# Attention units written out, row maxima by halves of the queries, causal pieces of 384 and 128 columns in one bank

## The chip, the cores and the metric

The kernel runs on one core of a Trainium2 chip. The metric is the device time in microseconds of one launch; of several runs the median counts. Before the change it is 2156.62 us (three runs, 2148.72 to 2158.24).

## The reference, cut to what matters

The program is a stack of two layers on x of 4 x 1024 x 128: a state-space scan, a gated mixture of experts, an attention with a relative position bias, and an attention under a causal mask with a second mixture of experts, each between layer norms and gates. The change touches the two attentions only. Both have 16 heads of 8 channels over 1024 tokens in 4 batches:

```python
att = jnp.einsum('bhqd,bhkd->bhqk', q, k) * (1.0 / math.sqrt(HS))
att = att + compute_bias(rel_emb, t, t)
att = jax.nn.softmax(att, axis=-1)
o = jnp.einsum('bhqk,bhkd->bhqd', att, v)
...
scores = jnp.einsum('bhqd,bhkd->bhqk', q, k)
causal = jnp.tril(jnp.ones((s, s), bool))
scores = jnp.where(causal, scores, neg)
attn = jax.nn.softmax(scores, axis=-1)
ctx = jnp.einsum('bhqk,bhkd->bhqd', attn, v)
```

## The kernel before, in words

`attend` does one attention; it is called with `a.causal` false for the first (tiles named `ba_`, BA below) and true for the second (`ca_`, CA). The work is cut into units: one batch b and one group g of four heads, 16 units. Queries and keys lie in `qop` and `kop` as three bfloat16 parts of each value, 48 rows per head, two heads one above the other in the partitions (a pair), so the two matmuls of a pair use different rows of the array.

In every unit there are three kinds of work:

- **Top turns** (line 1078, with the mask matmuls of line 1088 in CA): for a pair of heads, a tile of 128 queries and up to 512 keys PE writes scores with the queries on the partitions into one of two double banks, and DVE takes the row maxima (line 1178). When all turns of a unit are done, DVE joins the two key halves (line 1183), PE transposes the 128 x 32 maxima (line 1071), DVE writes them negated as bfloat16 (`negm`, line 1175), and SP sends four transfers (`largest`, line 1016), one a head, into row 48 of `qop`. `kop` holds ones there, so the score matmul subtracts the maximum by itself.
- **Score pairs** (line 1104): with the keys on the partitions and up to 512 queries in the free dimension, two matmuls of 49 rows, one for each head of a pair, into two of three banks. ACT takes the exponent from the bank into the ring (line 1215). A **piece** is a key tile i with a half of the queries; it has four heads, so two pairs: a pair is a **step** here. In CA a piece has only the queries from key tile i on, and it is 512, 384, 256 or 128 wide; a unit has 12 of them, in BA 16.
- **Value turns** (line 1123): two pieces later (`LAG`), the weights of a piece times the values, four heads in four column groups, into one bank that collects a half of the queries; ACT copies the half to `osb` (line 1200), and SP stores a unit's outputs after the second half (line 1023). GpSimd multiplies the ring's near keys with the bias (line 1262, BA) or clears the triangle (line 1255, CA) before that.

The order of PE is written out by hand: `run` goes through the pieces, and for each step issues the score pair, the top turns that `plan_tops` has set there, and one part of a value turn. The top turns are those of the unit after; the plan has them end `AHEAD` = 0.17 of a unit before the unit's end, and puts the transpose `GAP` = 3 steps after the last turn. The first unit's turns all stand before its first score.

The units are run by `units`: unit 0, then a loop over the batches whose body is four units, then the last three. Each engine has this loop for itself. SP's queue in a unit is: the 12 loads of the operands of the unit after next (line 833), `largest` of the next unit, and the store of this one, each behind its wait.

Of the kernel before, what the change touches and what calls it, by code (L numbers as in the profile page):

```python
# [14 lines left out]
BF16 = mybir.dt.bfloat16  # L15
# [5 lines left out]
P = 128  # L21
# [815 lines left out]
def attend(nc, k, a):  # L837
# [4 lines left out]

    causal, tag = a.causal, a.tag + "at_"
    RING = 16
    LAG = 2
    NV = 1 if causal else 3
    NBANK = 3
    AHEAD = 0.17
    GAP = 3

    def pieces():  # L860

        order = ([0, 1, 2, 3, 4, 5, 6, 7],) * 2 if causal else ([1, 5, 2, 6, 0, 7, 3, 4], [3, 0, 6, 1, 5, 2, 7, 4])
        out = []
        for half in range(2):
            for i in order[half]:
                q0, q1 = half * CH, (half + 1) * CH
                if causal:
                    q0 = max(q0, i * P)  # L870
                if q0 < q1:
                    out.append((i, half, q0, q1))
        return out
# [4 lines left out]
    NPAIR = HG // 2  # L878
    last_of = {half: max(n for n, p in enumerate(PIECES) if p[1] == half) for half in range(2)}
    first_of = {half: min(n for n, p in enumerate(PIECES) if p[1] == half) for half in range(2)}  # L880

    def near(n):

        i, half, q0, q1 = PIECES[n]
# [3 lines left out]
    def segments(n):  # L888

        i, half, q0, q1 = PIECES[n]  # L890
        if causal:
            return [(0, q0, q1)]
        cuts = [(2, q0, min(q1, (i - 1) * P)), (0, max(q0, (i - 1) * P), min(q1, (i + 2) * P)), (1, max(q0, (i + 2) * P), q1)]
        return [s for s in cuts if s[1] < s[2]]

    def value_parts(n):

        segs = segments(n)
        if len(segs) == 1 and segs[0][2] - segs[0][1] > P:
            var, s0, s1 = segs[0]  # L900
            mid = s0 + (s1 - s0) // P // 2 * P
            segs = [(var, s0, mid), (var, mid, s1)]
        return segs[:(len(segs) + 1) // 2], segs[(len(segs) + 1) // 2:]

    TILES = [0, 7, 1, 6, 2, 5, 3, 4]

    def top_keys(i):
        return (i + 1) * P if causal else L

    TURNS = [(pair, i, k0, min(top_keys(i), k0 + CH)) for pair in range(NPAIR) for i in TILES  # L910
             for k0 in range(0, top_keys(i), CH)]
    NT_ = len(TURNS)
    NA_ = NT_ + 1
    NQ_ = NP_ * NPAIR

    def plan_tops():

        a = [2 * (k1 - k0) + 150 for pair, i, k0, k1 in TURNS]  # L920
        b = [p[3] - p[2] + 64 for p in PIECES for _ in range(NPAIR)]
        ends = [sum(a[:n + 1]) / sum(a) - AHEAD for n in range(NT_)]
        out = [[] for _ in b]

        def turn_at(x):
            return min(t for t in range(len(b)) if sum(b[:t + 1]) >= x * sum(b) - 1e-6)

        for n, x in enumerate(ends):
            if x > 0:
                out[turn_at(x)].append((0, n))  # L930
        last = turn_at(ends[-1]) + GAP
        out[last].append((0, NT_))
        for n, x in enumerate(ends):
            if x <= 0:
                out[max(last, turn_at(1 + x))].append((1, n))
        return out

    NEARS = [n for n in range(NP_) if (PIECES[n][2] == PIECES[n][0] * P if causal else near(n))]

    with ExitStack() as c:  # L940
# [7 lines left out]
        top = sb("top", [P, 2, HG, TB])  # L948
        negm = sb("negm", [HG * TB, P], BF16)
# [7 lines left out]
        mrow = [sem(f"mrow{g}") for g in range(NG)]  # L957
        stored = sem("stored")
# [5 lines left out]
        A_BANK, B_BANK, O_BANK = 0, 4, 7  # L964

        def place(j):
            return 64 * (j % 2), j // 2


        def unit(b, g):  # L970
            return b * NG + g

        def after(b, g):
            return (b, g + 1) if g < NG - 1 else (b + 1, 0)

        def before(b, g):
            return (b, g - 1) if g else (b - 1, NG - 1)
# [12 lines left out]
        def is_first(b, g):  # L990
            return isinstance(b, int) and b == 0 and g == 0

        def is_last(b, g):
            return isinstance(b, int) and b == B - 1 and g == NG - 1

        def bank_of(g, t):
            return (g * NB_ + t) % NBANK

        def bank_free(g, t):

            if t >= NBANK:
                return t - NBANK + 1
            last = (g - 1) % NG
            return max(x + 1 - NB_ for x in range(NB_) if bank_of(last, x) == bank_of(g, t) and x + 1 - NB_ <= 0)

        first = projection(nc, k, a)
        with nc.Block() as block:
            @block.sync
            def _(sp):
                first.sync(sp)  # L1010

                def largest(b, g):
                    sp.wait_ge(a_read, (unit(b, g) + 1) * NA_)
                    for j in range(HG):
                        base, pair = place(j)
                        sp.dma_start(qop[base + ROWS:base + ROWS + 1, g, pair, :],
                                     negm[j * TB:(j + 1) * TB, :]).then_inc(mrow[g], 16)

                def store(b, g):
                    u = unit(b, g)  # L1020
                    sp.wait_ge(o_copied, 2 * (u + 1))
                    for j in range(HG):
                        sp.dma_start(a.o[b, g * HG + j, :, :], osb[32 * j:32 * j + VA, :]).then_inc(stored, 16)

                def invert():

                    sp.wait_ge(pv_done, (unit(B - 1, NG - 2) + 1) * NP_)
                    sp.wait_ge(stored, unit(B - 1, 0) * HG * 16)
# [6 lines left out]
                def step(b, g):  # L1035


                    far = after(*after(b, g))
                    if not (isinstance(far[0], int) and far[0] == B):
                        if not is_first(b, g):  # L1040
                            sp.wait_ge(pv_done, unit(b, g) * NP_ - LAG)
                        load_operands(sp, k, a, *far)
                    if not is_last(b, g):
                        largest(*after(b, g))
                    else:
                        invert()
                    store(b, g)

                load_operands(sp, k, a, 0, 1)
                largest(0, 0)  # L1050
                units(sp, step)
                sp.wait_ge(stored, B * NG * HG * 16)
# [3 lines left out]
            def _(pe):  # L1056
                first.tensor(pe)

                def top_turn(b, g, n):


                    turn = unit(b, g) * NA_ + n
                    slot = A_BANK + 2 * ((g * NA_ + n) % 2)
                    if n == 0:
                        pe.wait_ge(loads[g], (b + 1) * NLOAD)

                    if not (isinstance(turn, int) and turn < 2):
                        pe.wait_ge(a_read, turn - 1)
                    if n == NT_:
                        pe.wait_ge(joined, unit(b, g) + 1)  # L1070
                        nc.tensor.transpose(k.ps[0:HG * TB, slot, 0:P], top[:, 0, :, :].rearrange("p j i -> p (j i)"),
                                            k.cst[:, C_ID:C_ID + P]).then_inc(a_filled, 1)
                        return
                    pair, i, k0, k1 = TURNS[n]
                    diag = causal and k0 <= i * P < k1
                    for x in range(2):
                        rows = slice(64 * x, 64 * x + ROWS)
                        ins = nc.tensor.matmul(k.ps[:, slot + x, 0:k1 - k0], qop[rows, g, pair, i * P:(i + 1) * P],  # L1078
# [5 lines left out]
                def add_mask(slot, at):  # L1084
                    for part in range(2):
                        for x in range(2):
                            rows = slice(64 * x, 64 * x + 64)
                            ins = nc.tensor.matmul(k.ps[:, slot + x, at:at + P], k.half[rows, part, 0, :], k.half[rows, part, 1, :],
# [3 lines left out]
                def score_pair(b, g, n, pair):  # L1092
                    i, half, q0, q1 = PIECES[n]
                    u = unit(b, g)
# [4 lines left out]
                    if not is_first(b, g) or t + 1 >= NBANK:  # L1099
# [999 lines left out]
```

## Time and profile before

| | |
|---|---|
| runs | 2156.62 us median (2148.72 to 2158.24) |
| profiled execution | 2163.23 us, its span 2161.4 us |
| mean granted clock of TensorE | 0.880 |
| PE, DVE, ACT, POOL busy | 1726.3, 1528.8, 1183.4, 845.2 us |
| BA, first score matmul to last copy | 552.7 to 1223.9 us |
| CA, first score matmul to last copy | 1348.65 to 1831.3 us |

The page gives the busy time of each engine over the whole span and the costliest groups of instructions. A view by stretches gives the same for any part of the span, with the granted clock (1.00 is the upper level, 2.4 GHz; 0.50 the lower, 1.2 GHz). The timeline has the instructions in order; like ones in a row stand as one line with their count, and the time that an engine stood idle before one stands in brackets behind it, with the instruction that ended it. PE's spans are modelled at their ends: two matmuls of a pair show as 0.39 us while the next starts 0.23 us after the first. SP's rows are the issue of transfers, not their data.

### The profile page before, as it was taken

What the parts mean: (1) busy time and instruction counts of PE and PEld (TensorE: products, weight loads), DVE (VectorE), ACT (ScalarE), POOL (GpSimd) and SP (SyncE); (2) the same over time, 40 slices, a digit from 0 to 9 for tenths busy, and PEclk for the clock granted to TensorE, in tenths of its full rate; (3) what the DMA queues carried; (4) which work ended last, traced back from release to release, by engine and by line L of the source; (5) the groups of instructions that cost most, each with busy time, mean ns of one, the idle gap of its engine ahead of it and who ended that gap; (6) DMA issues with size and microseconds to landing.
All of it is one profiled execution on the core that took longest, in us unless ns stands there. A gap on an engine that the chain in (4) does not pass through costs nothing. (4 is left out here: it accounts for less than half of the span.)

```text
span 2161.4 us, 44387 instructions
## 1 busy us (share of the span) xinstructions
PE 1726.3 (80%) x14756; PEld 776.0 (36%) x14756; DVE 1528.8 (71%) x2661; ACT 1183.4 (55%) x2278; POOL 845.2 (39%) x1066
## 2 busy tenths in 40 slices
PE   5799999987899989989998536988988887600992
PEld 2666666652122222222222223333333332500772
DVE  4768888878899989989897177776777772570224
ACT  3222222232689878878888533676676776300332
POOL 1100000024477777777777533121111221156354
PEclk8799999997799999999999867898899997555996
DMA  2193000004001001001100315111111110401444
GB/s 77 60 138 78 0 0 0 0 12 140 15 21 35 19 20 37 19 20 27 28 19 5 79 26 154 27 37 24 33 37 37 35 24 14 126 33 55 124 138 139
DMA packets 93747, 103.32 MB, mean 48 GB/s; under 512 B 27137, under 2 KB 61649, under 8 KB 93041
## 3 DMA queue, kind: packets, MB, share of 16 engines
q1 hardware_dynamic: 89456, 92.33, 17.6%
q0 software_dynamic: 4096, 8.43, 1.1%
q8 instruction: 119, 1.95, 0.4%
q14 instruction: 76, 0.61, 0.1%
HBM read 63.65 MB, written 36.80 MB: 46 GB/s over the span
## 5 line engine op out<-in xcount | busy, mean ns | idle before, releaser
L1178 DVE TENSOR_REDUCE ba_at_top<-ps 128x2 f32<-128x1024 f32 x512 | 592.8, 1219 | 36.3 <-PE ps L1078 30.9
L1215 ACT ACTIVATE ba_at_ring<-ps 128x512 f32<-128x512 f32 x1024 | 556.6, 596 | 98.2 <-PE ps L1104 86.3
L1262 POOL TENSOR_TENSOR ba_at_ring<-ba_at_ring,rb_near 128x256 f32<-128x256 f32 (+2 forms) x640 | 480.0, 783 | 199.0 <-ACT ba_at_ring L1215 198.6
L1178 DVE TENSOR_REDUCE ca_at_top<-ps 128x2 f32<-128x1024 f32 (+3 forms) x384 | 352.7, 955 | 86.3 <-PE ps L1078 42.5
L1215 ACT ACTIVATE ca_at_ring<-ps 128x512 f32<-128x512 f32 (+3 forms) x768 | 335.5, 490 | 132.0 <-PE ps L1104 123.1
L1078 PE MATMUL ps<-kop,qop 48*128 48x512 bf16 (+3 forms) x1792 | 345.4, 386 | 65.4 <-DVE ba_at_top L1178 31.1
L1104 PE MATMUL ps<-qop,kop 49*128 49x512 bf16 (+3 forms) x1792 | 343.7, 380 | 60.5 <-DMA qop<-ca_at_negm 14.3
L1123 PE MATMUL ps<-ba_at_ring,ba_at_low 128*32 128x256 f32 (+2 forms) x4096 | 339.4, 405 | 18.1 <-ACT ba_at_osb L1200 15.6
L1104 PEld LDWEIGHTS ps<-qop,kop 49*128 49x128 bf16 x1792 | 86.7, 93 | 442.0 <-ACT ba_at_ring L1215 245.7
L1255 POOL TENSOR_SCALAR_AFFINE_SELECT ca_at_ring<-ca_at_ring 128x512 f32<-128x512 f32 x128 | 81.3, 636 | 417.5 <-ACT ca_at_ring L1215 417.5
L520 ACT ACTIVATE gm_sg<-ps,gm_bias 128x512 f32<-128x512 f32 x128 | 88.0, 687 | 236.3 <-PE ps L460 236.3
L1123 PE MATMUL ps<-ca_at_ring,ca_at_low 128*32 128x256 f32 (+1 forms) x2816 | 210.0, 373 | 7.7 <-ACT ca_at_osb L1200 6.5
L604 DVE SCALAR_TENSOR_TENSOR gm_y<-ps,gm_w,gm_y 128x128 f32 (+1 forms) x512 | 143.9, 343 | 31.0 <-DVE gm_bef L377 16.8
L1123 PEld LDWEIGHTS ps<-ba_at_ring,ba_at_low 128*32 128x32 f32 x4096 | 82.6, 109 | 210.8 <-issue 144.7
L466 PEld LDWEIGHTS ps<-gm_w,gm_hc 128*128 128x128 f32 x1024 | 135.1, 193 | 62.6 <-issue 48.4
L652 POOL TENSOR_TENSOR gm_gated<-gm_y,row 128x512 f32 x8 | 10.1, 1267 | 350.6 <-DVE gm_y L604 350.6
L1078 PEld LDWEIGHTS ps<-kop,qop 48*128 48x128 bf16 x1792 | 90.1, 95 | 144.6 <-DVE ca_at_top L1178 62.1
L466 PE MATMUL ps<-gm_w,gm_hc 128*128 128x128 f32 x1024 | 136.0, 276 | 0.7 <-DVE gm_hc L592 0.7
L459 PE MATMUL ps<-hT,gm_w 128*128 (+1 forms) x256 | 134.1, 606 | 0.0
L460 PE MATMUL ps<-hT,gm_w 128*128 (+1 forms) x256 | 132.4, 599 | 0.0
L592 DVE SCALAR_TENSOR_TENSOR gm_hc<-ps,gm_bias,gm_sg 128x512 f32<-128x512 f32 x128 | 95.5, 746 | 44.2 <-ACT gm_sg L520 43.5
L1711 POOL DMA_INDIRECT expert_rows_out<-ex_eo,ex_to x64 | 61.3, 958 | 76.0 <-DVE ex_eo L1860 61.1
(316 smaller groups left out, 1696.3 us busy)
## 6 DMA issues: line engine op xcount, KB each, us to landing
cs_fc<-in_fc_w SPq DMA_DIRECT2D x32, 256.0 KB, 2.8
qk_parts<-ba_at_ring SPq DMA_DIRECT2D x24, 256.0 KB, 3.6
qop<-qk_parts SPq DMA_DIRECT2D x64, 96.0 KB
kop<-qk_parts SPq DMA_DIRECT2D x64, 96.0 KB
qk_parts<-ca_at_ring SPq DMA_DIRECT2D x24, 256.0 KB, 3.6
ex_xi<-expert_rows_in SPq DMA_DIRECT2D x16, 258.0 KB, 3.1
expert_rows_in<-gm_zero SPq DMA_DIRECT2D x1, 4096.0 KB
expert_rows_out<-gm_zero SPq DMA_DIRECT2D x1, 4096.0 KB
```

The costliest lines, as they stand in the source:

```text
L459: nc.tensor.matmul(k.ps[:, A + e % 2, :], w1[:, e, :], k.hT[:, tok], start=True, stop=True)
L460: nc.tensor.matmul(k.ps[:, C + e % 2, :], w3[:, e, :], k.hT[:, tok], start=True, stop=True).then_inc(up, 1)
L466: ins = nc.tensor.matmul(k.ps[:, O + e % 2, j * P:(j + 1) * P], hc[:, e % 2, j * P:(j + 1) * P], w2[:, e, :], start=True, stop=True)
L520: nc.scalar.activation(sg[:, e % 2, :], k.ps[:, A + e % 2, :], ACT.Silu, bias=bias[:, 0, e:e + 1]).then_inc(silu, 1)
L592: nc.vector.scalar_tensor_tensor(hc[:, e % 2, :], k.ps[:, C + e % 2, :], bias[:, 1, e:e + 1], sg[:, e % 2, :], ALU.add, ALU.mult).then_inc ...
L604: ins = nc.vector.scalar_tensor_tensor(yt, k.ps[:, O + e % 2, j * P:(j + 1) * P], w[:, t, e], yt, ALU.mult, ALU.add)
L1078: ins = nc.tensor.matmul(k.ps[:, slot + x, 0:k1 - k0], qop[rows, g, pair, i * P:(i + 1) * P], kop[rows, g, pair, k0:k1], start=True, stop= ...
L1104: ins = nc.tensor.matmul(k.ps[:, bank[x], 0:q1 - q0], kop[rows, g, pair, i * P:(i + 1) * P], qop[rows, g, pair, q0:q1], start=True, stop=True)
L1123: ins = nc.tensor.matmul(k.ps[32 * j:32 * j + 32, O_BANK, s0 - half * CH:s1 - half * CH], vs[:, g % 2, var, i, j, :], ring[:, (n % (RING / ...
L1178: nc.vector.tensor_reduce(top[:, k0 // CH, 2 * pair:2 * pair + 2, i], k.ps[:, slot:slot + 2, 0:k1 - k0], AX.X, ALU.max).then_inc(a_read, 1)
L1215: nc.scalar.activation(ring[:, t % RING, 0:q1 - q0], k.ps[:, B_BANK + bank_of(g, t), 0:q1 - q0], ACT.Exp).then_inc(exped, 1)
L1262: ins = nc.gpsimd.tensor_tensor(w, w, a.near[:, g * HG + j, lo - (i - 1) * P:hi - (i - 1) * P], ALU.mult)
```

## The change

- The loop over the batches is gone: all 16 units are written out on each engine, and waits are on constants.
- The top turns go by halves of the queries: turns of tiles 0 to 3, then 4 to 7. Each half has its own join, transpose (now 128 x 16), negation, row transfers (half as long) and semaphore. The transpose comes after two more turns in the list. Only half 0 of unit 0 stands ahead of the first score.
- A new plan spreads all turns of all units over all steps: unit u's turns begin `lead` of a unit before it, 0.7 in BA (AHEAD 0.2) and 1.0 in CA (AHEAD 0.28).
- In CA the pieces of 384 and of 128 columns of a half share a bank (two pairs of matmuls side by side) and one exponent, 512 wide: 10 pieces a unit and 40 exponents instead of 48. The ring's slots run on from unit to unit.
- SP issues the loads of the unit after next at the start of a unit, ahead of its other transfers, and stores each half of the outputs by itself.

```diff
     RING = 16
+    RP = RING // HG
     LAG = 2
...
-    AHEAD = 0.17
-    GAP = 3
+    AHEAD = 0.28 if causal else 0.2
+    NU = B * NG
...
         out = []
         for half in range(2):
...
+            q1 = (half + 1) * CH
+            for i in range(HB * half + 1):
+                out.append((half, [(i, half * CH, q1, 0)]))
+            i = HB * half
+            out.append((half, [(i + 1, (i + 1) * P, q1, 0), (i + 3, (i + 3) * P, q1, 3 * P)]))
+            out.append((half, [(i + 2, (i + 2) * P, q1, 0)]))
         return out
...
-    TILES = [0, 7, 1, 6, 2, 5, 3, 4]
+    TILES = ([0, 1, 2, 3], [4, 5, 6, 7])
...
+        for u in range(NU):
+            for half in range(2):
+                for t in turns_of(half):
+                    push((u, half, t))
+                due.append([2, (u, half, None)])
+        out.extend(d[1] for d in due)
         return out
...
+        begin1 = sum(step[:first_of[1] * NPAIR]) / sum(step)
+        lead = max(sum(cost[:n0]) / sum(cost), 1 - begin1) + AHEAD
...
+                when = u - lead + sum(cost[:n]) / sum(cost)
...
-        def units(eng, one):
-
-
-            one(0, 0)
-            with eng.Fori(0, B - 1) as b:
-                for g in range(1, NG):
-                    one(b, g)
-                one(b + 1, 0)
-            for g in range(1, NG):
-                one(B - 1, g)
...
+                load(1)
+                largest(0, 0)
+
+                for s in range(NU * NQ_ + (LAG + 1) * NPAIR):
+                    u, n = s // NQ_, s % NQ_ // NPAIR
+                    if s % NQ_ == 0 and u + 2 < NU:
+                        load(u + 2)
+                    for x in (STEPS[s] if s < len(STEPS) else ()):
+                        if ITEMS[x][2] is None:
+                            largest(*ITEMS[x][:2])
+                    if s % NPAIR == 0 and n == LAG and u:
+                        store(u - 1, 1)
+                    if s % NPAIR == 0 and n == last_of[0] + 1 + LAG:
+                        store(u, 0)
...
-                    if t == 0:
-                        pe.wait_ge(mrow[g], (b + 1) * HG * 16)
...
+                    if n == first_of[half] and pair == 0:
+                        pe.wait_ge(mrow[g][half], (b + 1) * HG * 16)
+
+                    if u * NB_ + t + 1 >= NBANK:
+                        pe.wait_ge(exped, u * NB_ + t + 2 - NBANK)
+                    for i, q0, q1, at in segs:
+                        for s in range(2):
+                            rows = slice(64 * s, 64 * s + ROWS + 1)
+                            ins = nc.tensor.matmul(k.ps[:, B_BANK + bank_of(u, t + s), at:at + q1 - q0],
+                                                   kop[rows, g, pair, i * P:(i + 1) * P], qop[rows, g, pair, q0:q1],
+                                                   start=True, stop=True)
                     ins.then_inc(b_filled, 1)
...
+                for x in range(turned_at[0, 0] + 1):
+                    top_turn(x)
+
+                for u in range(NU):
                     for n in range(NP_):
...
                         for pair in range(NPAIR):
-                            score_pair(b, g, n, pair)
...
+                            score_pair(u, n, pair)
+                            for x in STEPS[u * NQ_ + n * NPAIR + pair]:
+                                top_turn(x)
+                            if owner >= 0 and value_parts(vn)[pair]:
+                                value_turn(owner, vn, pair)
```

The rows below are the programs' orders, of before and of the change apart. `L1078`/`L1101` are top turns, `L1088`/`L1111` the mask, `L1071`/`L1089` the transpose, `L1104`/`L1127` score matmuls, `L1123`/`L1146` value matmuls.

PE at the start of BA, before (the rows go from the end of the projection to the first steps):

```order
L747 MATMUL ps<-rb_near,cst 128x512 x2
L1078 MATMUL ps<-kop,qop 128x512 x64
L1071 MATMUL ps<-cst,ba_at_top 32x128
L1078 MATMUL ps<-kop,qop 128x512 x10
L1104 MATMUL ps<-qop,kop 128x512 x2
```

And PE in BA's unit 0 with the change, from the last top turns ahead of it, and further down from the step before that with many turns:

```order
L1101 MATMUL ps<-kop,qop 128x512 x36
L1089 MATMUL ps<-cst,ba_at_top 16x128
L1127 MATMUL ps<-qop,kop 128x512 x2
L1101 MATMUL ps<-kop,qop 128x512 x2
L1127 MATMUL ps<-qop,kop 128x512 x6
L1101 MATMUL ps<-kop,qop 128x512 x2
```

```order
L1146 MATMUL ps<-ba_at_ring,ba_at_low 32x256 x4
L1127 MATMUL ps<-qop,kop 128x512 x2
L1101 MATMUL ps<-kop,qop 128x512 x26
L1089 MATMUL ps<-cst,ba_at_top 16x128
L1146 MATMUL ps<-ba_at_ring,ba_at_low 32x256 x4
L1127 MATMUL ps<-qop,kop 128x512 x2
```

The first transpose comes after 18 turns (36 matmuls) instead of 32 turns, and 13 turns with the second transpose stand in one step of unit 0.

SP in CA between two units, before (a unit's store, then loads; the ISA rows set registers):

```order
L1023 DMA head_sums<-ca_at_osb 9x1024
L1041 ISA
L833 ISA
L833 DMA qop<-qk_parts 24x2x1024
L833 ISA
L833 DMA qop<-qk_parts 16x2x1024
```

With the change, from the last of the 12 loads at a unit's start to the first of the next:

```order
L833 DMA kop<-qk_parts 24x2x1024
L833 DMA kop<-qk_parts 16x2x1024
L833 DMA kop<-qk_parts 8x2x1024
L1028 DMA qop<-ca_at_negm 1x4x128 x4
L1035 DMA head_sums<-ca_at_osb 9x512 x4
L1028 DMA qop<-ca_at_negm 1x4x128 x4
L1035 DMA head_sums<-ca_at_osb 9x512 x4
L833 DMA qop<-qk_parts 24x2x1024
```

The first row transfer behind the loads is that of the unit's own half 1; the loads stood behind the store of the unit before.

## Rows read from the trace of the kernel before

**Rows 1.** Busy time by stretch: BA, CA, and CA at a loop jump.

```profile
core 0: us, PE busy (x) PEld busy (x) DVE busy (x) ACT busy (x) POOL busy (x), PEclk, DMA share, GB/s
806.00:848.00 42.00, 39.15 (x409) 11.16 (x407) 39.85 (x37) 37.01 (x69) 32.57 (x45) 1.00 0.10 24
1410.00:1440.00 30.00, 26.52 (x361) 10.32 (x355) 23.84 (x28) 21.99 (x52) 5.63 (x10) 1.00 0.14 33
1500.00:1530.00 30.00, 26.81 (x246) 8.90 (x250) 17.32 (x18) 17.00 (x37) 2.94 (x5) 0.60 0.14 33
```

**Rows 2.** Timeline of DVE, one unit of BA: start, us, instruction, idle before.

```profile
803.46 0.28 DVE L1175 TENSOR_SCALAR ba_at_negm<-ps 32x128 bf16<-32x128 f32 x1 [1.43 <-PE ps L1071]
803.79 30.08 DVE L1178 TENSOR_REDUCE ba_at_top<-ps 128x2 f32<-128x1024 f32 x26
834.08 7.25 DVE L1178 TENSOR_REDUCE ba_at_top<-ps 128x2 f32<-128x1024 f32 x6 [0.22 <-PE ps L1078]
841.37 0.71 DVE L1183 TENSOR_TENSOR ba_at_top<-ba_at_top 128x32 f32<-128x32 f32 x1
843.52 0.28 DVE L1175 TENSOR_SCALAR ba_at_negm<-ps 32x128 bf16<-32x128 f32 x1 [1.43 <-PE ps L1071]
```

**Rows 3.** Timeline of DVE in CA, the negation.

```profile
1562.46 0.28 DVE L1175 TENSOR_SCALAR ca_at_negm<-ps 32x128 bf16<-32x128 f32 x1 [1.98 <-PE ps L1071]
```

**Rows 4.** Timeline of all engines, CA outside the loop: transfers and their waiter.

```profile
1740.74 2.71 SPq L1016 DMA_DIRECT2D qop<-ca_at_negm  x4
...
1744.56 0.39 PE L1104 MATMUL ps<-qop,kop 49*128 49x512 bf16 x2 [0.62 <-DMA qop<-ca_at_negm]
...
1751.50 1.09 SPq L833 DMA_DIRECT2D qop<-qk_parts  x3
...
1754.93 1.06 SPq L833 DMA_DIRECT2D kop<-qk_parts  x3
```

**Rows 5.** Timeline of PE after a jump back of the loop, BA.

```profile
766.69 0.39 PE L1104 MATMUL ps<-qop,kop 49*128 49x512 bf16 x2 [3.58 <-issue]
...
768.25 0.61 PE L1104 MATMUL ps<-qop,kop 49*128 49x512 bf16 x2
...
770.23 0.60 PE L1104 MATMUL ps<-qop,kop 49*128 49x512 bf16 x2
```

**Rows 6.** Timeline of PE, steady steps of BA.

```profile
808.22 0.39 PE L1104 MATMUL ps<-qop,kop 49*128 49x512 bf16 x2
...
809.39 0.39 PE L1104 MATMUL ps<-qop,kop 49*128 49x512 bf16 x2
```

**Rows 7.** Timeline of ACT, copies of second halves: BA units 0, 14; CA 0, 12 to 14.

```profile
604.30 0.59 ACT L1200 COPY ba_at_osb<-ps 128x512 f32<-128x512 f32 x1
...
1188.32 0.59 ACT L1200 COPY ba_at_osb<-ps 128x512 f32<-128x512 f32 x1
...
1388.77 0.59 ACT L1200 COPY ca_at_osb<-ps 128x512 f32<-128x512 f32 x1
...
1748.78 0.59 ACT L1200 COPY ca_at_osb<-ps 128x512 f32<-128x512 f32 x1
...
1776.99 0.59 ACT L1200 COPY ca_at_osb<-ps 128x512 f32<-128x512 f32 x1
...
1805.71 0.59 ACT L1200 COPY ca_at_osb<-ps 128x512 f32<-128x512 f32 x1
```

**Rows 8.** Timeline of PE, the first score matmuls of BA and of CA.

```profile
552.70 0.64 PE L1104 MATMUL ps<-qop,kop 49*128 49x512 bf16 x2
...
1348.65 0.61 PE L1104 MATMUL ps<-qop,kop 49*128 49x512 bf16 x2 [1.37 <-DMA qop<-ca_at_negm]
```

**Rows 9.** Timeline of ACT, last unit of BA, where no top turns are left.

```profile
1190.23 11.94 ACT L1215 ACTIVATE ba_at_ring<-ps 128x512 f32<-128x512 f32 x22 [0.32 <-PE ps L1104]
```

**Rows 10.** Costliest groups of the page: count, busy us, mean ns, idle before.

```profile
L1178 DVE TENSOR_REDUCE ca_at_top<-ps 128x2 f32<-128x1024 f32 (+3 forms) x384 | 352.7, 955 | 86.3 <-PE ps L1078 42.5
```

**Rows 11.** Timeline of PE in CA, a unit's first score of each half.

```profile
1566.65 0.39 PE L1104 MATMUL ps<-qop,kop 49*128 49x512 bf16 x2 [0.68 <-DMA qop<-ca_at_negm]
...
1574.80 0.39 PE L1104 MATMUL ps<-qop,kop 49*128 49x512 bf16 x2
```

**Rows 12.** DMA from 1560 to 1592 us in 40 slices: busy tenths.

```profile
DMA  0010000000000002353044542420000000000000
```

More of the change, by code:

```diff
@@ L907, in top_keys @@
+    if causal:
+        NEARS = [n for n in range(NP_) if any(q0 == i * P for i, q0, q1, at in PIECES[n][1])]
+    else:
+        NEARS = [n for n in range(NP_) if near(n)]
     def top_keys(i):
         return (i + 1) * P if causal else L
[L910 to L935, printed above, removed]
-        return out
@@ L938, in attend, with turns_of, turn_list, push @@
-    NEARS = [n for n in range(NP_) if (PIECES[n][2] == PIECES[n][0] * P if causal else near(n))]
+    TILES = ([0, 1, 2, 3], [4, 5, 6, 7])
+    def turns_of(half):
+        return [(pair, i, k0, min(top_keys(i), k0 + CH)) for pair in range(NPAIR) for i in TILES[half]
+                for k0 in range(0, top_keys(i), CH)]
+    def turn_list():
+        out, due = [], []
+        def push(item):
+            out.append(item)
+            for d in due:
+                d[0] -= 1
+            while due and due[0][0] <= 0:
+                out.append(due.pop(0)[1])
+        for u in range(NU):
[4 more added lines that the diff above has]
+        out.extend(d[1] for d in due)
+        return out
@@ L964, in attend, with where, slot_of, bank_of @@
         A_BANK, B_BANK, O_BANK = 0, 4, 7
[L966 to L977, printed above, removed]
-        def units(eng, one):
-            one(0, 0)
-            with eng.Fori(0, B - 1) as b:
-                for g in range(1, NG):
-                    one(b, g)
-                one(b + 1, 0)
-            for g in range(1, NG):
-                one(B - 1, g)
[L990 to L1004, printed above, removed]
+        JOINS = 1 if causal else 2
+        def where(u):
+            return u // NG, u % NG
+        def slot_of(x):
+            return A_BANK + 2 * (x % 2)
+        def bank_of(u, t):
+            return (u * NB_ + t) % NBANK
+        def ring_of(u, n):
+            return (u * NP_ + n) % RP
         first = projection(nc, k, a)
@@ L1033, in invert @@
                         sp.dma_start(weight_sums(a, e), few[:, e, :]).then_inc(few_out, 16)
[L1035 to L1045, printed above, removed]
-                        invert()
[L1047 to L1052, printed above, removed]
+                load(1)
[11 more added lines that the diff above has]
+                        store(u, 0)
+                    if s == (NU - 1) * NQ_ + (LAG + 1) * NPAIR:
+                        invert()
+                for half in range(2):
+                    sp.wait_ge(stored[half], NU * HG * 16)
                 sp.wait_ge(few_out, (B - 1) * 16)
@@ L1115, in value_turn @@
                             pe.wait_ge(vs_ready, u + 1)
-                        if n == first_of[half] and not (is_first(b, g) and half == 0):
+                        if n == first_of[half] and (u or half):
                             pe.wait_ge(o_copied, 2 * u + half)
@@ L1266, in _ @@
                 pool.wait_ge(vs_zero, 1)
-                values(0, 0)
-                units(pool, bias)
+                values(0)
+                for u in range(NU):
+                    for n in NEARS:
+                        if n == NEARS[len(NEARS) // 2]:
+                            next_values(u)
+                        if causal:
+                            select(u, n)
+                        else:
+                            weigh(u, n)
 def weight_sums(a, b):
```

318 lines of the change are left out of this document (164 added, 154 removed).

## The prediction

> **What bounds the kernel now.** I read the granted clock and busy tenths first, then the busy time per stretch, then the timelines of each engine inside one unit of attention. A unit is one batch of one group of four heads; BA (bidirectional) and CA (causal) have 16 each. The stretch table [rows 1] shows BA held by DVE: 39.85 of 42 us, beside 39.15 for PE and 37.01 for ACT. CA is held by PE: 26.52 of 30 us, with DVE at 23.84 and ACT at 21.99. No engine has much room, so what can go is waits, the start of each layer, and the loop.
>
> Four losses are to be seen. **First**, at the end of each unit DVE joins the maxima, then waits 1.43 us for the transpose in BA [rows 2] and 1.98 us in CA [rows 3], since the transpose is the next thing it needs; in CA, PE then waits for the negated maxima's rows, 0.62 us in the row shown [rows 4]. **Second**, the loop over the batches: at its jump back PE stands 3.58 us with the releaser "issue", and comes back at the lower clock, where one step (score, top, value) takes 770.23 - 768.25 = 1.98 us [rows 5] instead of 809.39 - 808.22 = 1.17 us [rows 6]. In CA the stretch at such a jump has a granted clock of 0.60, and 246 matmuls against 361 [rows 1]. **Third**, nothing but top work can run until all maxima of unit 0 are there. **Fourth**, ordinary coupling of three nearly full engines, which I leave as it is.
>
> **The change part by part.** I measure the units by ACT's copies of a unit's second half of outputs, which stand four steps into the next BA unit. In BA they go from 604.30 to 1188.32, 14 units of 41.7 us; in CA from 1388.77 to 1805.71, 14 units of 29.8 us [rows 7].
>
> *BA, start.* Only the first half's maxima come ahead: 18 turns and a transpose instead of 32 and one. A turn costs DVE 1.15 us: 26 in 30.08 us, the last of 1.22, so 28.86 / 25 [rows 2]. 14 x 1.15 = **-16 us**. The first score matmul is at 552.7 now [rows 8].
>
> *BA, unit 0.* The 14 turns of half 1 that were ahead of it now stand inside it, and the list puts 13 turns and the transpose into one step (the second place of the order rows). DVE takes 13 x 1.15 = 15 us for them, and score and value work is queued behind them on PE. Now unit 0 takes 604.30 - 552.7 = 51.6 us to its copy [rows 7, 8], 47 of it before unit 1. The new one: 11 steps with three turns among them, 1.08 us each by ACT's pace of 0.54 us an exponent (22 in 11.94 [rows 9]) at best and 1.98 us at the lower clock, the first four without value work, so 15; then 15; then 20 steps at 1.17 to 1.98, so 23 to 30. That is 53 to 60: **+11 us**, bounds +6 to +13.
>
> *BA, units.* DVE needs 32 x 1.154 = 36.9 us of turns, two joins of 0.71 instead of one, and two negations of 0.28 instead of one [rows 2]: 38.9 us. The wait of 1.43 us goes, because each transpose now comes two turns after the last of its half, and DVE has those two to do. With some 0.2 us for each half's restart (0.22 us in the row [rows 2]), 39.3 us. A unit between loop jumps and clock falls takes 843.52 - 803.46 = 40.06 us now [rows 2]; the mean of 41.7 has those too. 14 x (41.7 - 39.3) = **-34 us**; bounds 38.5 (the turns at 1.14) and 40.06 (the wait comes back elsewhere): -45 to -23. ACT's 64 exponents and two copies at 0.54 [rows 9] are 35.6 us and stay covered. The added join and negation, the doubled stores (eight of half the length) and row transfers lie on DVE and SP; SP works some 13 us a unit after it (4.5 + 2 x 2.7 + stores).
>
> *CA, start.* 10 turns instead of 24 ahead of the first score, at a mean of 0.955 us [rows 10]: 14 x 0.955 = **-13 us**. The first score is at 1348.65 now [rows 8].
>
> *CA, unit 0.* It must do those 14 turns before half 1 can start, and its step 6 waits for them and for the rows: 13.4 + two turns, transpose and negation (3) + 3.8 = 20 us; the 14 steps of half 1 at about 1.3 are 18, and six more us lead to the copy: 45 against 1388.77 - 1348.65 = 40 [rows 7, 8]. **+5 us**, bounds +2 to +10.
>
> *CA, units.* The last units are outside the loop and go at 1776.99 - 1748.78 = 28.2 us [rows 7] already: so much the written-out form is worth, 1.6 us a unit, without the rest of the change. From there: the wait of 0.62 us for rows of half 0 goes, since these are now 13 steps early [rows 4]. The pieces of 384 and 128 columns share one bank and one exponent, so 40 exponents a unit instead of 48; the matmuls' columns stay the same, and ACT is not the bound, so I count 0.6 us for the handshakes between PE and ACT that go, no more. 28.2 - 1.2 = 27.0, **14 x 2.8 = -39 us**. The floor is PE's busy share: 28.2 x 26.52 / 30 = 24.9 us [rows 1]; the upper bound is 28.2. So -68 to -22.
>
> *The step to watch.* SP now issues the 12 operand loads of unit u+2 at a unit's start, ahead of the rows of half 1's maxima (the third place of the order rows). Written out, 12 loads take from 1751.50 to 1755.99, 4.5 us [rows 4]. Rows go from first issue to PE's release in 1744.56 - 1740.74 = 3.8 us [rows 4]. So half 1 may start 8.3 us into the unit. PE reached it 1574.80 - 1566.65 = 8.15 us after the unit's start [rows 11], with about as much top work as the new first six steps. I take a wait of 0 to 0.3 us, inside the 27.0. The slices of DMA are busy to 1581.6, some 1.5 us after the last load issue at 1580.08 [rows 12], so rows behind a load could also come 1.5 us later: a wait of 1.7 us. The Trainium skill, "DMA: Bandwidth & Descriptors", section "Two DMAs through the same engine are not ordered", says that within one queue of one engine descriptors start in order. By it the rows start after the loads' data, and the sum would be 14 x 1.7 = 24 us worse; no run here shows a short transfer right behind a load.
>
> *Nothing* for the last units (no top work in them, as now), and nothing for the rest of the program, which is the same text. Written-out code is longer, but the units outside the loop run without "issue" waits of the size of the jump's.
>
> **Sum.** BA -16 + 11 - 34 = -39; CA -13 + 5 - 39 = -47; together -86 us. The profiled execution took 2163.2 us, 0.3% over the median of 2156.6; I take 86 off both, and forecast **2071 us** for the median.
>
> **The rivals.**
> 1. *Slower: the load ahead of half 1's rows.* PE stands at step 6 of each CA unit, and what counts is whether its clock falls after that. A wait of 1.7 us alone gives 2071 + 24 = 2095. With the price of a jump (the stretch with clock 0.60 did 115 of 361 matmuls less: 9.6 us [rows 1]), it is 14 x 9.6 = 134 more: 2205, slower. It turns into a loss at 86 / 14 = 6.1 us a unit. For it: the queue order. Against it: the loads have nearly the time they need, and waits of 0.6 us for rows leave the clock at 1.00 [rows 1, 4].
> 2. *The waits only change places.* The three engines are so full that the removed waits come back in the next step (slots, banks, copies): BA units 40.06 + 0.9 for clock falls = 41, CA units 28.2. Then BA -16 + 11 - 10 and CA -13 + 5 - 22, together -45: 2112. For it: ACT, PE and DVE each wait on one another in steady steps already.
> 3. *Everything falls to the floor of the fullest engine.* BA 38.5 (-45), CA 25.5 (-60): -118 with the starts, 2039; with unit 0 at its lower bounds, 2031.
> 4. *No effect.* Written-out code stalls for its instructions as often as the loop did, and unit 0's burst eats the starts: 2157. Against it the straight units of CA, 28.2 us.
>
> **How the numbers follow.** Forecast 0.62 (2045 to 2095); rival 1 0.10, of which 0.04 slower than before; rival 2 0.13; rival 3 0.12; rival 4 0.03. The range 2025 to 2112 leaves out rival 4, most of rival 1's dear half and the edges of 2 and 3. About 0.5% (11 us) is what a measurement of this kernel can tell from no change: faster 0.62 + 0.06 + 0.13 + 0.12 = 0.93, same 0.03, slower 0.04.
>
> **What would show it.** BA: first score matmul near 537; a gap of ACT of some 14 us in unit 0; DVE's wait before the negation near nothing; copies 39.3 apart; joins twice as many at 0.7. CA: first score 13 us after the start less; copies 27 apart; no wait over 1 us on the maxima's rows. No "issue" wait over 3 us in either layer. I am wrong if BA copies stay over 40.5 apart (DVE was not the bound), if CA copies stay at 28 or more, or if PE waits there for the rows of half 1 by more than a microsecond.

## The result, and the profile after

| | before | after |
|---|---|---|
| median of 4 runs, us | 2155.48 | 2119.37 |
| lowest to highest, us | 2148.72 to 2158.24 | 2116.52 to 2122.09 |
| ratio, 95% interval | | 0.9837 (0.981 to 0.9864) |
| profiled execution, span, us | 2163.2, 2161.4 | 2120.14, 2118.4 |

The change saves 36 us where 86 were forecast; 2119 lies 7 us above the range, and next to the rival in which the waits only change places (2112). That nearness is in part luck: the rival had 10 us from the BA units, where 18 came, and its first and last units were 11 us too cheap. I cut the time at the same places as before: the first scores [rows 8] and ACT's copies of second halves [rows 7]. ACT's timeline of the kernel after, the copies of BA units 0, 14, 15 and of CA units 0 and 14:

```profile
601.41 0.59 ACT L1206 COPY ba_at_osb<-ps 128x512 f32<-128x512 f32 x1
...
1167.77 0.59 ACT L1206 COPY ba_at_osb<-ps 128x512 f32<-128x512 f32 x1
...
1206.85 0.59 ACT L1206 COPY ba_at_osb<-ps 128x512 f32<-128x512 f32 x1 [2.92 <-PE ps L1146]
...
1367.70 0.59 ACT L1206 COPY ca_at_osb<-ps 128x512 f32<-128x512 f32 x1
...
1765.27 0.59 ACT L1206 COPY ca_at_osb<-ps 128x512 f32<-128x512 f32 x1
```

PE's timeline, the first scores of BA and of CA:

```profile
535.33 0.61 PE L1127 MATMUL ps<-qop,kop 49*128 49x512 bf16 x2 [4.56 <-DMA qop<-ba_at_negm]
...
1316.80 0.61 PE L1127 MATMUL ps<-qop,kop 49*128 49x512 bf16 x2 [7.06 <-DMA qop<-ca_at_negm]
```

The terms, with those of the prediction beside them (the CA start counts from the first top turn, 1300.49 after; before, that, at 1320.37, was 28.3 us ahead of the first score):

| term, us | predicted | measured | from |
|---|---|---|---|
| BA start | -16 | -17.4 | 535.33 - 552.70 |
| BA unit 0 | +11 | +14.5 | 66.1 against 51.6 |
| 14 BA units | -34 | -17.7 | 40.45 against 41.72 each |
| last BA unit | 0 | +4.1 | 39.1 against 35.0 |
| CA start | -13 | -12.0 | 16.3 against 28.3 |
| CA unit 0 | +5 | +10.8 | 50.9 against 40.1 |
| 14 CA units | -39 | -19.4 | 28.40 against 29.78 each |
| last CA unit | 0 | -2.3 | 22.7 against 25.0 |

They sum to -39 of the 43 us by which the spans differ. Half of what was expected of the steady units is missing, 36 us, and 11 more went into the first and last units. The stretches that answer to [rows 1]; the second is where the loop jumped before, at a clock of 0.60:

```profile
852.00:892.45 40.45, 37.03 (x390) 9.91 (x386) 38.39 (x37) 35.49 (x66) 31.65 (x44) 1.00 0.11 25
...
1500.00:1530.00 30.00, 26.08 (x350) 10.27 (x346) 23.74 (x29) 22.17 (x46) 6.77 (x12) 1.00 0.15 33
```

DVE's timeline in a BA unit, as in [rows 2]:

```profile
866.11 5.94 DVE L1186 TENSOR_REDUCE ba_at_top<-ps 128x2 f32<-128x1024 f32 x5 [0.19 <-PE ps L1101]
872.09 0.97 DVE L1191 TENSOR_TENSOR ba_at_top<-ba_at_top 128x16 f32<-128x16 f32 x1
872.98 2.34 DVE L1186 TENSOR_REDUCE ba_at_top<-ps 128x2 f32<-128x1024 f32 x2
875.25 0.27 DVE L1183 TENSOR_SCALAR ba_at_negm<-ps 16x128 bf16<-16x128 f32 x1
875.81 10.46 DVE L1186 TENSOR_REDUCE ba_at_top<-ps 128x2 f32<-128x1024 f32 x9 [0.30 <-PE ps L1101]
887.16 5.75 DVE L1186 TENSOR_REDUCE ba_at_top<-ps 128x2 f32<-128x1024 f32 x5 [0.88 <-PE ps L1101]
892.94 0.17 DVE L1191 TENSOR_TENSOR ba_at_top<-ba_at_top 128x16 f32<-128x16 f32 x1
```

The negation no longer waits, as predicted: 1.43 us became nothing. But DVE now waits for PE's turns, 0.19, 0.30, 0.88 and (at 855.51) 0.39 us in this unit. PE's timeline shows where PE stood: on DVE ahead of a transpose, and on GpSimd's bias ahead of a value turn, which comes just before DVE's 0.88.

```profile
874.25 0.28 PE L1089 MATMUL ps<-cst,ba_at_top 128*16 128x128 f32 x1 [1.12 <-DVE ba_at_top L1186]
...
885.73 0.85 PE L1146 MATMUL ps<-ba_at_ring,ba_at_low 128*32 128x384 f32 x8 [0.83 <-POOL ba_at_ring L1265]
```

In CA the same, one wait of PE on DVE around each of the two transposes:

```profile
1502.99 0.29 PE L1101 MATMUL ps<-kop,qop 48*128 48x256 bf16 x2 [1.24 <-DVE ca_at_top L1186]
...
1514.02 0.28 PE L1089 MATMUL ps<-cst,ca_at_top 128*16 128x128 f32 x1 [0.98 <-DVE ca_at_top L1186]
```

So two questions: do these waits of PE cost time (theory A), or does something else set the pace (theory B), and how much of the gain is the loop alone (theory U)?

### The profile page after: what moved, and what is told of

It reads as the page before. It is cut to its first block and busy times, and to the rows that moved or that the text cites. A ratio compares the mean times of both kernels' runs of the same rounds, so it can differ in the third digit from the quotient of the medians.

```text
span 2118.4 us, 39953 instructions
## 1 busy us (share of the span) xinstructions
PE 1674.3 (79%) x14532; PEld 762.4 (36%) x14532; DVE 1538.3 (73%) x2709; ACT 1171.7 (55%) x2150; POOL 844.9 (40%) x1066
## 5 line engine op out<-in xcount | busy, mean ns | idle before, releaser
L1219 ACT ACTIVATE ca_at_ring<-ps 128x512 f32<-128x512 f32 (+1 forms) x640 | 319.9, 553 | 127.8 <-PE ps L1127 121.8
L1101 PE MATMUL ps<-kop,qop 48*128 48x512 bf16 (+3 forms) x1792 | 332.1, 370 | 64.4 <-DVE ca_at_top L1186 41.0
L1127 PE MATMUL ps<-qop,kop 49*128 49x512 bf16 (+3 forms) x1792 | 325.1, 371 | 30.9 <-DMA qop<-ca_at_negm 7.1
L1146 PE MATMUL ps<-ba_at_ring,ba_at_low 128*32 128x256 f32 (+2 forms) x4096 | 331.9, 397 | 20.6 <-POOL ba_at_ring L1265 14.7
L1127 PEld LDWEIGHTS ps<-qop,kop 49*128 49x128 bf16 x1792 | 83.1, 93 | 381.7 <-ACT ba_at_ring L1219 218.6
L1146 PE MATMUL ps<-ca_at_ring,ca_at_low 128*32 128x256 f32 (+2 forms) x2560 | 196.8, 381 | 8.4 <-issue 4.6
L1146 PEld LDWEIGHTS ps<-ba_at_ring,ba_at_low 128*32 128x32 f32 x4096 | 82.0, 108 | 211.4 <-issue 122.0
L1101 PEld LDWEIGHTS ps<-kop,qop 48*128 48x128 bf16 x1792 | 96.3, 95 | 127.0 <-issue 65.5
```

Source lines behind the costliest of these rows:

```text
L1101: ins = nc.tensor.matmul(k.ps[:, slot + s, 0:k1 - k0], qop[rows, g, pair, i * P:(i + 1) * P], kop[rows, g, pair, k0:k1], start=True, stop= ...
L1127: ins = nc.tensor.matmul(k.ps[:, B_BANK + bank_of(u, t + s), at:at + q1 - q0], kop[rows, g, pair, i * P:(i + 1) * P], qop[rows, g, pair, q ...
L1146: ins = nc.tensor.matmul(k.ps[32 * j:32 * j + 32, O_BANK, s0 - half * CH:s1 - half * CH], vs[:, u % 2, var, i, j, :], ring[:, ring_of(u, n ...
L1219: nc.scalar.activation(ring[:, ring_of(u, n) * HG + t % HG, 0:width(n)], k.ps[:, B_BANK + bank_of(u, t), 0:width(n)], ACT.Exp).then_inc(ex ...
```

## The experiments

"Against after" takes the kernel after's 2119.37 us. A ratio is to the kernel before on the same chip; on these chips the kernel before had medians of 2153.79 to 2159.34 us, so a few microseconds against after say little by themselves, and the units carry the reading. Units are means of 14, from the copies as above.

**1. The loop alone.** The kernel before, its units in straight code:

```diff
-            one(0, 0)
-            with eng.Fori(0, B - 1) as b:
-                for g in range(1, NG):
-                    one(b, g)
-                one(b + 1, 0)
-            for g in range(1, NG):
-                one(B - 1, g)
+            for b in range(B):
+                for g in range(NG):
+                    one(b, g)
```

> The kernel before with its units written out and nothing else changed. Theory U (most of the gain is the loop alone): the loop's jumps go, one per four units, and with them the low clock behind each; the causal units fall from 29.8 to about 28.2 us (what the written-out units took before) and the non-causal ones from 41.7 to about 41.0, so 9 x 1.6 + 9 x 0.7 = about 20 us, 2130 to 2140 us. Theory H (the halves and the shared banks carry the gain): under 8 us, above 2147 us.

Measured 2127.03 us, ratio 0.9873 (0.982 to 0.9926); CA units 28.23, BA units 40.87. Theory U holds, 3 us below its bracket: some 28 of the 36 us are the loop, and the intervals of this kernel and of the kernel after overlap. In CA the rest of the change gave the steady units nothing: 28.40. In BA it gave 0.4 us a unit, and the clock shows from where. Six microseconds before and behind a transpose of this run:

```profile
876.00:882.00 6.00, 4.80 (x48) 1.32 (x45) 4.39 (x6) 4.34 (x8) 5.12 (x7) 1.00 0.01 2
882.00:888.00 6.00, 5.94 (x52) 1.29 (x49) 5.31 (x6) 3.58 (x7) 3.57 (x5) 0.72 0.01 2
```

Behind PE's wait (0.88 us, at 881.53) the clock falls once in the unit; in the unit of the kernel after, shown above, it is 1.00 throughout. A unit of before with the clock up took 40.06 us [rows 2], less than 40.45. Outside the steady units, beside this run, the two starts save 29 us, and the two first units and BA's last one give 34 us back.

**2. The transpose one step later** on PE and SP:

```diff
-                at[x] = max(at[x], at[x - 1], 0)
+                at[x] = max(at[x] + (ITEMS[x][2] is None), at[x - 1], 0)
```

> The kernel after, each transpose one step later on the tensor and sync queues, with the same order of turns. Theory A (the transpose stands so close behind its turns that PE waits there, and PE's steps are the bound): the waits of 1.1 and 0.4 us in a non-causal unit and of 1.0 us in a causal one go; non-causal units 40.45 to about 39.2, causal 28.4 to about 27.4 us: -25 to -35 us against the kernel after, about 2090 us. Theory B (the wait is slack: VectorE's 37.9 us per unit and the hand-overs behind them set the pace, and another wait takes its place): within 6 us of the kernel after, 2113 to 2126 us.

Measured 2109.97 us, ratio 0.9794 (0.9763 to 0.9825), 9 us against after. CA units 27.44, BA units 40.45 as in the kernel after: A in CA, B in BA, so the time lies between the two brackets.

**3. The transpose one turn behind its half**, with the edit of run 2:

```diff
-                due.append([2, (u, half, None)])
+                due.append([1, (u, half, None)])
```

> The kernel after, each transpose put one turn behind its half's last turn in place of two, and one step later than that turn's step: in the non-causal part it stays in the same step but ahead of that step's turn. Theory A: PE then waits only for the last reduction and the join (until about 1 us less); half of the gain of the former run, 2098 to 2108 us. Theory B: within 6 us of the kernel after. A third way: VectorE now takes the negation ahead of one more reduction and waits for PE there, as it did before the change (1.4 us per unit): slower than the kernel after, 2125 to 2140 us.

Measured 2096.48 us, ratio 0.973 (0.9693 to 0.9767), 23 us against after, 2 us below theory A's bracket. ACT's copies, CA units 0 and 14, are 26.90 us a unit apart:

```profile
1368.80 0.59 ACT L1206 COPY ca_at_osb<-ps 128x512 f32<-128x512 f32 x1
...
1745.44 0.59 ACT L1206 COPY ca_at_osb<-ps 128x512 f32<-128x512 f32 x1
```

With the turns in the same halves and the same pieces, the place of two transposes is worth 1.5 us a CA unit in the mean and 1.2 in the usual one (28.17 to 26.95; the mean of the kernel after has one unit of 30.82 with a fall of the clock). The BA unit is 40.45 again. The third way (DVE waits) did not come.

**4. The pieces apart**, 12 in a CA unit:

```diff
-            out.append((half, [(i + 1, (i + 1) * P, q1, 0), (i + 3, (i + 3) * P, q1, 3 * P)]))
-            out.append((half, [(i + 2, (i + 2) * P, q1, 0)]))
+            for j in range(1, HB):
+                out.append((half, [(i + j, (i + j) * P, q1, 0)]))
```

> The kernel after with the causal pieces of 384 and 128 columns apart again: 12 pieces per unit, each with its own bank and exponent. The non-causal part doesn't change. If the shared bank is worth something: ScalarE's 8 more exponents of 128 columns per unit and two more hand-overs, about 0.6 us per causal unit, 10 us slower, about 2130 us. If the causal units are bound elsewhere: within 5 us, 2114 to 2124 us.

Measured 2193.5 us, ratio 1.0182 (1.0149 to 1.0215): slower than before, 74 us against after. Neither theory had that. A CA unit takes 33.0 us in the mean, and TensorE's clock falls in every one (0.74 to 0.94 by unit). In the stretches below, which lie in two units, it is mostly at the lower of its levels for 19 us:

```profile
1500.00:1503.00 3.00, 2.26 (x35) 1.08 (x31) 2.15 (x4) 2.17 (x4) 0.76 (x2) 1.00 0.38 107
...
1503.00:1515.00 12.00, 10.69 (x108) 4.16 (x110) 5.11 (x8) 5.16 (x15) 2.82 (x5) 0.57 0.27 48
...
1517.00:1524.00 7.00, 6.73 (x51) 1.86 (x51) 4.49 (x6) 3.91 (x8) 0.00 (x0) 0.51 0.06 11
```

Ahead of each fall PE waits for DVE around a transpose (0.56 and 0.54 us up to 1503.42; 0.35 and 0.79 up to 1516.93). The expectation of run 8 below takes these 19 us for one unit's; the two units' mean clocks of 0.87 and 0.80 say that it is less in each.

**8. Pieces apart, with the edits of run 3:**

> The causal pieces apart again, as in the run that cost 74 us, but with each transpose one turn behind its half, as in the best run so far. Theory C (what the apart pieces cost is mostly TensorE's clock, which fell to the lower level twice in each causal unit of that run, 0.57 and 0.51 granted over 19 of 33 us, behind PE's waits for VectorE): with those waits shorter the clock stays up and the causal unit is 27.0 to 28.5 us, 2098 to 2122 us. Theory X (the pieces apart cost by themselves, in exponents and hand-overs): the unit stays above 31 us, above 2150 us.

Measured 2148.46 us (10 runs, 2136.19 to 2156.23), ratio 0.9943 (0.9915 to 0.9971): neither bracket. The trace has both: from unit 2 to unit 7 the clock is 1.00 and the unit 28.55 us, later it falls in each unit (0.89 to 0.92) and most units take 30.69. Two units of this run, and behind them two of run 4:

```profile
1425.88:1454.43 28.55, 25.16 (x340) 9.95 (x338) 22.34 (x28) 21.73 (x52) 5.49 (x9) 1.00 0.16 35
1629.40:1660.09 30.69, 27.39 (x344) 10.58 (x338) 22.34 (x28) 21.73 (x52) 5.49 (x9) 0.89 0.15 34
...
1474.75:1507.04 32.29, 28.11 (x344) 10.68 (x339) 22.43 (x28) 21.69 (x51) 5.48 (x9) 0.87 0.16 32
1507.04:1541.27 34.23, 30.18 (x344) 10.61 (x339) 23.03 (x28) 21.70 (x52) 5.48 (x9) 0.80 0.13 27
```

For the same matmuls PE is busy 25.16 us at a clock of 1.00, 27.39 at 0.89, and 28.11 and 30.18 in run 4. So most of run 4's price is the clock and the waits ahead of its falls (theory C). Why the clock of run 8 begins to fall after unit 7, in the same order of work, stays open. At a clock of 1.00 the shared bank is worth 28.55 - 26.95 = 1.6 us a unit by itself, more than the 0.6 I gave it. Halves with the pieces apart (28.55) are no better than no halves (28.15 in a unit of run 1).

**5. The start smoothed:** some turns of half 1 of unit 0 ahead of the first scores, the rest spread.

```diff
+    HEAD = turned_at[0, 0] + 1 + (8 if causal else 6)
...
-        early = [x for x in range(len(at)) if at[x] < 0 and x > turned_at[0, 0]]
-        room = first_of[1] * NPAIR - 1
+        early = list(range(HEAD, turned_at[0, 1] + 1))
+        room = first_of[1] * NPAIR - (2 if causal else 4)
...
-                for x in range(turned_at[0, 0] + 1):
+                for x in range(HEAD):
```

> The kernel after with the start of each attention smoothed: 6 (non-causal) and 8 (causal) turns of unit 0's second half go ahead of the first scores, while the rows travel, and the rest of that half is spread evenly over the steps up to its transpose, in place of 13 and 19 items in one step. If the burst is what makes unit 0 long (theory S): non-causal unit 0 from 66.1 us (first score to its last copy) to about 52 to 56, causal from 50.9 to about 42 to 46, steady units unchanged: about -20 us against the kernel after, 2095 to 2105 us. Rival: VectorE has to do the same turns anyway and only the place of the wait changes: within 5 us, 2114 to 2124 us.

Measured 2101.34 us, ratio 0.9729 (0.9692 to 0.9765), 18 us against after. BA unit 0 took 584.53 - 537.40 = 47.1 us in place of 66.1, CA unit 0 42.6 in place of 50.9. Theory S holds. What the burst had cost shows in the timelines of DVE and of ACT in the kernel after: DVE stood idle for 4.53 us ahead of eleven reductions in a row, and then ACT for 15.04 us, while PE had nothing but turns to issue:

```profile
553.55 12.53 DVE L1186 TENSOR_REDUCE ba_at_top<-ps 128x2 f32<-128x1024 f32 x11 [4.53 <-PE ps L1101]
...
569.46 1.09 ACT L1219 ACTIVATE ba_at_ring<-ps 128x512 f32<-128x512 f32 x2 [15.04 <-PE ps L1127]
```

**6. Another order of BA's pieces:**

```diff
-            order = ([1, 5, 2, 6, 0, 7, 3, 4], [3, 0, 6, 1, 5, 2, 7, 4])
+            order = ([5, 1, 6, 2, 0, 7, 3, 4], [3, 0, 6, 1, 5, 2, 7, 4])
```

> The kernel after with pieces 0 and 1, and 2 and 3, of the non-causal first half swapped (keys 5, 1, 6, 2 in place of 1, 5, 2, 6), so that GpSimd no longer has three pieces of bias in a row at a unit's edge. Theory P (VectorE's work of 38.4 us plus the idle time that PE's other waits hand on to it make the 40.45 us): PE's wait of 0.83 us on GpSimd and VectorE's 0.9 us behind it go, the non-causal unit falls to about 39.6 us, -12 us against the kernel after, about 2107 us. Rival (the 40.45 us, the same in three orders of the transposes, have another cause): the unit stays at 40.4 to 40.5 us. The causal part doesn't change.

Measured 2113.51 us, ratio 0.9777 (0.9746 to 0.9808). BA units 40.00. PE's wait for GpSimd is gone, and DVE's waits for PE over 13 units fall from 23.0 to 14.2 us, 0.68 a unit; 0.45 of it reach the unit, half of what I expected. As the transposes stay in place, this and the next run point to DVE's chain as the pace of BA.

**7. Shorter reductions in BA:**

```diff
+                    k1 = k1 if causal else k1 - 128
                     nc.vector.tensor_reduce(top[:, k0 // CH, half, :, pair, i % HB], k.ps[:, slot:slot + 2, 0:k1 - k0],
```

> The kernel after with each non-causal reduction over 768 of its 1024 values: it leaves out a quarter of the keys of every row maximum. VectorE's work per non-causal unit falls by about 32 x 0.24 = 7 us, from 38.4 to about 31. If VectorE is the bound there: the unit falls to what PE and ScalarE allow, 32 steps of 1.11 us and their waits, about 37 to 38 us, and 14 units give -35 to -45 us, 2075 to 2085 us. If not: 40 us and more, 2110 to 2120 us.

Measured 2095.67 us, ratio 0.9693 (0.9653 to 0.9733), between the two brackets; BA units 38.82. The whole of BA from 640 to 1160 us:

```profile
640.00:1160.00 520.00, 491.29 (x5128) 131.80 (x5124) 414.68 (x469) 474.17 (x882) 419.09 (x574) 1.00 0.10 23
```

DVE's work falls to 414.68 / 520 x 38.82 = 31.0 us a unit, but the unit by 1.6 us only: the next limit seems to be PE, at 36.7 us with its waits on GpSimd and on ACT's copies (1.2 us). DVE is the pace, with little behind it.

**12. GpSimd's bias on one column:**

```diff
                     lo, hi = near(n)
+                    hi = lo + 1
```

> The kernel after with GpSimd's non-causal bias multiplied into one column of each near piece only: it leaves out the bias of the other columns. Theory L (VectorE's join of 0.97 us ends only when the GpSimd multiplication that runs at its start ends, in the kernel after 872.09 + 0.97 = 873.06 beside 873.02, and it stands on VectorE's path): both joins of a unit take about 0.2 us, PE's wait for GpSimd goes too, and the non-causal unit falls from 40.45 by 0.8 + 0.45 (what the other order gave) to about 39.2 us. Rival (the join's length is its own, or slack behind it takes it up): the unit stays at 40.0 us, as with the other order of the pieces.

Measured 2099.39 us, ratio 0.9735 (0.9654 to 0.9816). BA units 39.21, as theory L said. The edit takes PE's waits on GpSimd away too; run 6 gives 0.45 us of the 1.24 for those, and the rest is what the joins fell by (below). The join of half 0 in this run:

```profile
861.34 0.18 DVE L1191 TENSOR_TENSOR ba_at_top<-ba_at_top 128x16 f32<-128x16 f32 x1
```

**9. Loads behind the rows:**

```diff
-                    if s % NQ_ == 0 and u + 2 < NU:
-                        load(u + 2)
                     for x in (STEPS[s] if s < len(STEPS) else ()):
...
+                    if s % NQ_ == 3 and u + 2 < NU:
+                        load(u + 2)
```

> The kernel after with SyncE's loads of the unit after next issued at the unit's fourth step, behind the row transfers that are due by then, in place of the unit's first step. Rival 1 of the prediction (the loads ahead of the rows hold PE up in every unit): the causal unit falls by 0.3 us and more, at least 5 us against the kernel after. Against it (in the kernel after the rows are issued 1.9 us behind their transpose in a causal unit and still come in time): the units stay at 28.2 and 40.45 us, 2115 to 2124 us.

Measured 2121.26 us, ratio 0.9837 (0.9794 to 0.988); units 28.17 (two of 30.8) and 40.47. In the kernel after itself PE has no wait on row transfers in the steady units. Rival 1 is out.

**10. The edits of 3, 5 and 6 together:**

> The three edits that helped in one kernel: each transpose one turn behind its half (causal unit 28.2 to 26.95 us), the start smoothed (-23.6 us by the last copies of unit 0) and the other order of the non-causal pieces (40.45 to 40.0 us). If they add: 2119 - 14 x 1.25 - 20 - 6 = about 2075 us, 2068 to 2082. If they overlap, as where the transpose's wait had covered another: 2083 to 2095 us.

Measured 2068.72 us, ratio 0.9577 (0.9534 to 0.9621): they add, to within 7 us of the 2075. BA units 40.16 (run 6: 40.00), CA units 26.88. This beats both kernels, by 87 and 51 us.

**11. The first rows ahead of the loads**, with at most two turns in a step of unit 0:

> The combined kernel, and at the start of each attention the first rows ahead of the loads of unit 1 on SyncE (in the causal part of the kernel after, the loads hold the rows back from 1310.05 to 1312.68 us), the loads of later units at the fourth step, and no more than two turns in a step of unit 0. If PE's wait for the first rows is on the path: 2 to 5 us less than the combined kernel. If the turns ahead of the first scores cover it already: within 2 us of it.

Measured 2070.73 us, ratio 0.9589 (0.9547 to 0.9632): no difference. The turns ahead of the first scores cover the rows already: in run 10 PE waits 0.64 us for the first rows in CA and not at all in BA.

## Why the prediction was wrong

- **The loop** was right: "1.6 us a unit" in CA [rows 7] is what run 1 shows. It is the one part of the steady gain that came in full.
- **CA units, "28.2 - 1.2 = 27.0"** failed, by 20 us. I took off what goes and looked for no new wait: the new waits were put at nothing, without a reason. Each transpose stands in the step of its last two turns, so PE waits there for DVE, 1.24 and 0.98 us. The wait for rows went, but the halves by themselves gained nothing (28.55 in run 8 against 28.15 in run 1, both at a clock of 1.00); the shared bank gave 1.6 us where I had 0.6; and the place of the transposes took 1.2 of it back. Run 3 moves the transposes and has 26.90; that this is so near to my 27.0 is luck, since one term was too small by 1.0 and another, the 0.62 for the rows, did not come. That waits came back elsewhere is rival 2, to which I gave 0.13, and "CA copies stay at 28 or more" was the sign that I had named.
- **BA units, "some 0.2 us for each half's restart"** failed, by 16 us. DVE sets the pace (runs 6, 7, 12), its work was 38.4 us (I had 38.9), and the negation's wait went. But DVE's idle time behind PE's own waits is 1.8 us in place of 0.4; 0.7 of it goes with PE's wait on GpSimd (run 6). The full-clock unit of before, 40.06 us, had been the upper bound. Against it, the 1.43 us of the negation's wait went, but DVE's waits for PE's turns rose from 0.22 us [rows 2] to 1.8, and two joins and two negations take 1.7 us where one of each took 1.0. So the unit stands above the bound, and the gain is the loop's jumps and a fall of the clock. PE's wait at the transpose was slack here, since moving it did nothing.
- **Unit 0** was mis-sized, by 3.5 and 5.8 us: +14.5 and +10.8 (for CA the terms 20 + 18 + 6 give 44, not 45). The mechanism was the one named, the burst, and ACT's gap of 15.04 us is the one forecast at some 14; run 5 takes 19.0 and 8.3 us of it back.
- **"Nothing for the last units (no top work in them, as now)"** was false for BA: ten of half 1's turns of a unit and their transpose stand in the first steps of the unit itself, so the last one has them too. It came out 4.1 us longer; no run takes these turns out of it, so that they are the whole cause is not shown. CA's last unit became 2.3 us shorter, which I had not foreseen either.
- **The starts** were right to 1.4 us.
- **The step to watch** was right: PE has no wait on rows in the steady units. In CA's start the first rows do stand right behind a load on SP, in BA's start they do not (the last load was issued 12 us before):

```profile
531.67 2.56 SPq L1028 DMA_DIRECT2D qop<-ba_at_negm  x4
...
1311.59 1.05 SPq L833 DMA_DIRECT2D kop<-qk_parts  x3
1312.68 2.58 SPq L1028 DMA_DIRECT2D qop<-ca_at_negm  x4
```

In CA PE was released at 1316.80, 4.1 us after the first issue; in BA at 535.33, 3.7 us after it. (The 3.8 us of [rows 4] are for transfers of twice the length.) Over the nine kernels in which PE waited for both, it is 3.64 to 3.67 us in BA and 3.65 to 4.53 in CA. So rows issued right behind a load came 0 to 0.9 us later, not 1.5. The Trainium skill, "DMA: Bandwidth & Descriptors", section "Two DMAs through the same engine are not ordered", whose rule I had priced at 24 us, is thus not shown to cost anything in the steady units. It speaks of the order in which descriptors start; the 1.5 us were my own reading of [rows 12].

## What to carry to other kernels

When a wait is removed by reordering, look for the engine that stands where the removed work used to: put the consumer of a result at least one step behind its producer on the queue of the engine that has the least room (here one turn and one step: worth 1.2 us a unit in CA, and nothing in BA, where DVE sets the pace), and read every edge (first unit, last unit) of the new order, not its middle. Price a change from a stretch at the full clock and count the clock's falls as a term of their own: in run 8 the same code took 28.55 us a unit at a clock of 1.00 and 30.69 at 0.89. And run the loop removed by itself first, since here it held some three quarters of the gain.

## What the chip showed that was not expected

A join of 128x16 on DVE takes 0.17 or 0.97 us, by what GpSimd does. POOL's timeline of the kernel after:

```profile
870.11 3.88 POOL L1265 TENSOR_TENSOR ba_at_ring<-ba_at_ring,rb_near 128x384 f32<-128x384 f32 x4 [0.75 <-ACT ba_at_ring L1219]
```

Spread evenly over the 3.88 us, the third of the four multiplications ends at 873.02; the join that starts at 872.09, while it runs, ends at 873.06. In run 12, with one-column multiplications, all joins take 0.175 us on average against 0.573, and the unit is 0.79 us below that of run 6. The Trainium skill, "SBUF — State Buffer", section "SBUF: two separate sides", says that a VectorE operation with two inputs in SBUF and a GpSimd operation that reads SBUF exclude each other for a whole instruction; the trace agrees, as far as the join's end goes.

TensorE's clock had the largest part in the dearest run, run 4: two stretches at 0.57 and 0.51, behind waits of 0.35 to 0.79 us with little matmul work around them. What in them makes it fall stays open: the kernel after has waits of 1.24 and 0.98 us there, and its clock stays at 1.00 in twelve of the fourteen CA units. In one unit (1649.65 to 1680.47, between two copies) it fell too, to a mean of 0.89, and the unit took 30.8 us; why that one did stays open.
